# Where the second feed-forward's weights are transposed and split, and a shared pool of PSUM banks in the attention

### What does this kernel compute?

```python
# layer 0 feed-forward: 8 experts, capacity 256 rows, widths 512 -> 2048 -> 512
h = gelu(einsum('ecd,edf->ecf', dispatched, w1)); out = einsum('ecf,efd->ecd', h, w2)
# layer 1 attention: 4 x 32 heads of width 16, 512 queries x 512 context rows, rotary positions
logits = einsum('bqhd,bkhd->bhqk', q, k) * scale; softmax; @ v; @ Wout + bout
# layer 1 feed-forward: 16 experts, width 352
for e in range(16):
    g = h @ w_gate[e].T          # w_gate, w_up: 16 x 352 x 512
    u = h @ w_up[e].T
    out = silu(g) * u @ w_down[e].T      # w_down: 16 x 512 x 352
    y = y + cw[:, e:e+1] * out
```

### Which lines change?

`expert_turner` is taken out of both routing blocks. The raw weights of all 16 experts are now loaded and transposed inside the block of the first feed-forward's experts, two experts of layer 1 for each of layer 0, in 22 pieces (banks 6 and 7 in turn, the even ones copied out by ScalarE, the odd ones by VectorE) put between the matmuls; the transposed weights are stored whole to WR, 4352 floats a partition and expert. During the attention they come back in 128 tiles of 544 floats, GpSimd makes the high part (a copy in the fast format) and the low part (a subtraction), and both go to WX, whose layout is now high parts first. In the attention the pieces of the plan draw their bank from one pool of three (4, 6, 7), the one that is free longest, and wait for its former user; some pieces move to other steps, `weighted` does two heads on every step instead of four on every other, GpSimd's four operations on a rotated chunk are issued by step, and ScalarE's copies of parts come at other distances.

```diff
@@ ffn0_route / ffn1_route
-    turner = expert_turner(k, sb, sem, "t0", 0, TURNED, (4, 5))        # "t1", TURNED, E in ffn1_route
-        turner.sync_first(sp)
-        turner.sync_rest(sp)
-        turner.pool_set(pool)
-        turner.scalar(act, 0, turner.pairs)
-        turner.tensor(pe, 0, turner.pairs)
-        turner.vector(dve, 0, turner.pairs)
@@ ffn0_experts, sync
+        def load_raw(x, g):
+            if g % 3 == 2:
+                sp.dma_start(raw[:, 2, 0:GATE].rearrange("p (c f) -> p c f", c=DC),
+                             k.ins["L1_ffn_w_down"][bass.ds(x, 1)].rearrange("o (c p) f -> p (o c) f", p=P)).then_inc(s_raw[2], 16)
+            else:
...
+        def kept_and_next(e, g, more=True):
...
+            sp.wait_ge(done, pieces)
+            sp.dma_start(k.WR[bass.ds(x0, 1), :, at:at + n].rearrange("o p n -> p (o n)"), turned[:, g % 3, 0:n]).then_inc(s_kept[g % 3], 16)
+            if more:
+                load_raw(x1, g)
...
+                if first(e):
+                    if q < 3:
+                        load_raw(e, q)
+                else:
+                    for g in ((1, 2), (3, 4), (5,), ())[q]:
+                        kept_and_next(e - 1, g)
+                if q == 3:
+                    kept_and_next(e, 0)
@@ ffn0_experts, tensor
+        def turn_weights(e, p):
+            g, i = place_of(p)
+            if i == 0:
+                pe.wait_ge(s_raw[g % 3], e * 32 + 16 * (g // 3 + 1) if g % 3 == 2 else e * 64 + 32 * (g // 3 + 1))
+            if not first(e) or p >= 2:
+                if p % 2:
+                    pe.wait_ge(s_wV, e * TURNS + (p - 1) // 2)
+                else:
+                    pe.wait_ge(s_wA, e * TURNS + p // 2)
+            bank = PS[:, 6 + p % 2, :]
+            if g % 3 == 2:
+                for c in range(DC):
+                    last = pe.transpose(bank[0:FC[i], c * P:(c + 1) * P], raw[:, g % 3, c * F1 + i * P:c * F1 + i * P + FC[i]], ident[:, :])
+            else:
+                for f, m in enumerate(FC):
+                    last = pe.transpose(bank[:, f * P:f * P + m], raw[0:m, g % 3, f * D + i * P:f * D + (i + 1) * P], ident[0:m, 0:m])
+            last.then_inc(s_wT, 1)
...
             for j in range(PAIRS):
...
                 last.then_inc(s_h, 1)
+                turn_weights(e, at + 2 * j)
+                turn_weights(e, at + 2 * j + 1)
...
                 hidden(e, q)
                 output(e, q - 1)
+                turn_weights(e, 6 * q + 2)
+                turn_weights(e, 6 * q + 3)
@@ ffn0_experts, scalar (vector alike, with tensor_copy out of bank 7)
+        def weights_out(e, p):
+            g, i = place_of(p)
+            if i < 2 and (not first(e) or g >= 3):
+                act.wait_ge(s_kept[g % 3], e * 32 + g // 3 * 16)
+            act.wait_ge(s_wT, e * (2 * TURNS) + (p + 1))
+            if p + 1 in UPTO:
+                act.wait_ge(s_wV, e * TURNS + p // 2)
+            m, n, at = turned_piece(p)
+            act.activation(at, PS[0:m, 6, 0:n], ACT.Copy).then_inc(s_wA, 1)
@@ attention
+        def split_weights(w):
+            pool.wait_ge(s.wl[w % 3], 16 * (w // 3 + 1))
+            pool.tensor_copy(high[:, w % 3, :], low[:, w % 3, :]).then_inc(s.wh, 1)
+            pool.wait_ge(s.wh, w + 1)
+            pool.tensor_tensor(low[:, w % 3, :], low[:, w % 3, :], high[:, w % 3, :].bitcast(F32), ALU.subtract).then_inc(s.wd, 1)
...
+        def free_bank(kind, count):
+
+            if user_before[kind, count]:
+                other, before = user_before[kind, count]
+                pe.wait_ge(readers[other], before)
+            return bank(kind, count)
...
-        def weighted(g, t):
+        def weighted(g, t, half):
...
-            pe.wait_ge(s.P, TB * (GH * g + GH - 1) + t + 1)
-            for j in range(GH):
+            pe.wait_ge(s.P, TB * (GH * g + 2 * half + 1) + t + 1)
+            for j in range(2 * half, 2 * half + 2):
...
-                if n % GH < 2 and t % 2 == 1 and 0 <= n // GH - 1 < HEADS // GH:
-                    weighted(n // GH - 1, 2 * (n % GH) + t // 2)
+                if n % GH < 2 and 0 <= n // GH - 1 < HEADS // GH:
+                    weighted(n // GH - 1, 2 * (n % GH) + t // 2, t % 2)
...
-                for kind, *x in finished(step - 7):
+                for kind, *x in finished(step - 13):
+                    if kind == "y":
+                        middle_part(x[0])
+                for kind, *x in finished(step - 9):
                     if kind == "y":
                         high_part(x[0])
-                for kind, *x in finished(step - 10):
-                    if kind == "y":
-                        middle_part(x[0])
...
-                if n % GH == 3 and t == 1 and 0 <= n // GH - 1 < HEADS // GH:
-                    divided(n // GH - 1)
+                if n % GH == 0 and t == 2 and 0 <= n // GH - 2 < HEADS // GH:
+                    divided(n // GH - 2)
```

More of the change, by code:

```diff
@@ L733 @@
 WALL = 2 * WG + 2 * WD
-GUH, GUL, DNH, DNL = 0, WG, 2 * WG, 2 * WG + WD
-TURNED = 6
+WRAW = WG + WD
+GUH, DNH, GUL, DNL = 0, WG, WRAW, WRAW + WG
 TURNS = 2 * DC + len(FC)
[L739 to L830, removed]
@@ L833, in ffn0_route, with place_of @@
+GROUP = (DC, DC, len(FC), DC, DC, len(FC))
+UPTO = tuple(sum(GROUP[:g + 1]) for g in range(6))
+GATE, DOWN = DC * F1, len(FC) * D
+def place_of(p):
+    group = next(g for g in range(6) if p < UPTO[g])
+    return group, p - (UPTO[group] - GROUP[group])
 def ffn0_route(nc, k, sb, sem, blk):
@@ L939, in ffn0_experts @@
     eo = sb("eo", [P, HALVES, D])
-    ga = sb("ga", [P, 4, D])
+    raw, turned = sb("raw", [P, 3, DOWN]), sb("turned", [P, 3, DOWN])
+    ga = raw[:, :, :].rearrange("p s (n d) -> p (s n) d", d=D)
+    s_raw, s_kept = [sem(f"s2_raw{r}") for r in range(3)], [sem(f"s2_kept{r}") for r in range(3)]
+    s_wT, s_wA, s_wV, s_wset = (sem(f"s2_{n}") for n in ("wT", "wA", "wV", "wset"))
     s_w1, s_w2 = [sem(f"s_w1_{r}") for r in range(2)], [sem(f"s_w2_{r}") for r in range(2)]
@@ L978, in step @@
                 sp.dma_start(w2[:, q % 2], W2[bass.ds(e, 1), q * 512:(q + 1) * 512, :].rearrange("o (c p) d -> p (o c) d", p=P)).then_inc(s_w2[q % 2], 16)
+                if first(e):
[6 more added lines that the diff above has]
+                    kept_and_next(e, 0)
         every_expert(sp, step)
+        for g in range(1, 6):
+            kept_and_next(E0 - 1, g, g < 3)
+        for r in range(3):
+            sp.wait_ge(s_kept[r], 16 * 2 * E0)
     @block.gpsimd
@@ L984, in _ @@
         pool.sem_inc(s_eofree, 1)
+        pool.memset(turned[:, :, :], 0.0).then_inc(s_wset, 1)
         with pool.Fori(0, E0, 1) as e:
@@ L989, in _ @@
             pool.sem_inc(s_eofree, 1)
+        pool.wait_ge(s_wT, 2 * TURNS * E0)
         for t in range(T):
@@ L1114, in hidden_low, with weights_out @@
             dve.tensor_tensor(hl[:, q % 2, at, :], hf[:, j], hh[:, q % 2, at, :].bitcast(F32), ALU.subtract).then_inc(s_hl, 1)
+        def weights_out(e, p):
+            g, i = place_of(p)
+            if i < 2 and (not first(e) or g >= 3):
+                dve.wait_ge(s_kept[g % 3], e * 32 + g // 3 * 16)
+            dve.wait_ge(s_wT, e * (2 * TURNS) + (p + 1))
+            if p + 1 in UPTO:
+                dve.wait_ge(s_wA, e * TURNS + (p + 1) // 2)
+            m, n, at = turned_piece(p)
+            dve.tensor_copy(at, PS[0:m, 7, 0:n]).then_inc(s_wV, 1)
         w1_low(0, 0)
         rows_low(0)
+        dve.wait_ge(s_wset, 1)
         def step(e):
             for q in range(NQF):
+                at = 6 * q - 2 if q else 0
                 if q + 1 < NQF:
@@ L1322, in attention_plan, with used_by, piece_banks, split_ticks @@
         put(GH * g, -2, 1, "mt", g)
-        put(GH * g, 6, 3, "turn", g)
+        put(GH * g, 8, 0, "turn", g)
     return plan
+def used_by(kind, *x):
+    if kind == "y":
+        return kind, x[0] + 1
+    if kind in ("mt", "turn"):
+        return kind, x[0] + 1
+    if kind == "ctx":
+        return kind, KD * x[0] + x[1] + 1
+    if kind == "v":
+        return kind, TB * (2 * x[0] + x[1]) + x[2] + 1
+    return kind, TB * x[0] + x[1] + 1
+def piece_banks(plan, banks):
+    first, last = {}, {}
+    for step in sorted(plan):
+        for what in plan[step]:
+            first.setdefault(used_by(*what), step)
+            last[used_by(*what)] = step
+    held = {bank: (-10000, None) for bank in banks}
+    bank_of, user_before = {}, {}
+    for use in sorted(first, key=lambda u: (first[u], last[u])):
+        bank = min(banks, key=lambda k: held[k][0])
+        bank_of[use], user_before[use] = bank, held[bank][1]
+        held[bank] = (last[use] + (4 if use[0] == "y" else 2), use)
+    return bank_of, user_before
+SPLIT = 544
+NSPLIT = E1 * WRAW // SPLIT
+def split_ticks():
+    late = [n for n in range(HEADS - NH) if n % NH < 18 or n % NH in (20, 22, 24)]
+    return [(n, 0) for n in late] + [(n, t) for n in range(HEADS - NH, HEADS + 2) for t in (0, 2)]
 NY = 8
@@ L1351, in attention @@
```

(68 more changed lines are left out.)

113 lines of the change are left out of this document (77 added, 36 removed), and 2 rows, old and new, of the table n.

### What does the profiler show before the change?

One profiled execution on the slowest core, in us unless ns is written; L12 is line 12 of the kernel. 1 busy time (PEld: TensorE's weight loads), 2 busy tenths in 40 slices (PEclk: granted clock), 3 DMA queues, 4 the chain that ended last, 5 costly groups with the idle time before them and its releaser, 6 DMA issues. The chain is left out here.

```text
span 3043.7 us, 38007 instructions
## 1 busy us (share of the span) xinstructions
PE 2380.1 (78%) x11549; PEld 1607.6 (53%) x11550; DVE 1557.4 (51%) x2180; ACT 1266.9 (42%) x2058; POOL 1001.8 (33%) x730
## 2 busy tenths in 40 slices
PE   4777676644999972698898989655539999999996
PEld 2222222533999961233333333253329999999996
DVE  6999999533555545475564767353312222222221
ACT  4666653222554531466464655313313232332322
POOL 3788886120000012413022130007403333333332
PEclk7999999655999985799897999855559999999998
DMA  5021130368655633323222221138977777777644
GB/s 197 14 105 73 39 111 0 113 250 344 215 198 202 221 110 122 118 75 91 67 82 74 63 89 46 52 127 311 366 250 210 182 204 172 189 180 195 139 77 106
DMA packets 198075, 439.73 MB, mean 144 GB/s; under 512 B 24790, under 2 KB 62690, under 8 KB 191768
## 3 DMA queue, kind: packets, MB, share of 16 engines
q1 hardware_dynamic: 166104, 367.27, 35.7%
q0 software_dynamic: 31872, 71.26, 10.9%
HBM read 288.46 MB, written 154.09 MB: 145 GB/s over the span
## 5 line engine op out<-in xcount | busy, mean ns | idle before, releaser
L2019 PE MATMUL PS<-W,xh 128*128 x1792 | 456.6, 328 | 18.5 <-SPq L1962 18.5
L1663 DVE TENSOR_REDUCE mx<-PS 128x1 f32<-128x512 f32 x512 | 338.3, 687 | 242.7 <-PE PS L1471 242.2
L1590 ACT ACTIVATE PT<-PS 128x512 f32<-128x512 f32 x512 | 294.4, 596 | 257.6 <-PE PS L1480 254.6
L361 PE MATMUL PS<-hC,ident 128*128 128x512 f32 x512 | 273.2, 662 | 139.3 <-DVE hC L580 139.3
L1978 POOL DMA_INDIRECT Y<-ob,slots x112 | 177.1, 1581 | 461.7 <-ACT ob L2088 353.8
L2019 PEld LDWEIGHTS PS<-W,xh 128*128 128x128 f32 x1792 | 314.5, 188 | 18.9 <-issue 18.9
L254 POOL TENSOR_TENSOR dB<-Bt,du 128x1024 f32<-128x1024 f32 x128 | 300.4, 2362 | 68.1 <-DVE PS L573 66.3
L573 DVE TENSOR_TENSOR_SCAN PS<-PS,dB 128x1024 f32<-128x1024 f32 x128 | 293.8, 2295 | 27.5 <-ACT PS L486 13.2
L2019 PE MATMUL PS<-W,xl 128*128 x896 | 287.7, 321 | 0.0
L361 PEld LDWEIGHTS PS<-hC,ident 128*128 128x128 f32 x512 | 94.9, 202 | 302.6 <-DVE hC L580 222.1
L2088 ACT ACTIVATE ob<-PS,slots 128x512 f32<-128x512 f32 x112 | 77.2, 689 | 413.9 <-DMA Y<-ob,slots 207.7
(11 more groups left out here) (299 smaller groups left out, 4881.7 us busy)
## 6 DMA issues: line engine op xcount, KB each, us to landing
WX<-turnedt SPq DMA_DIRECT2D x16, 4352.0 KB, 15.4
W<-WX SPq DMA_DIRECT2D x272, 256.0 KB
w<-in_L_ffn_w_dram SPq DMA_DIRECT2D x64, 1024.0 KB, 7.5
HK<-parts SPq DMA_DIRECT2D x192, 128.0 KB, 1.8
kqT<-HK SPq DMA_DIRECT2D x128, 192.0 KB
Bt<-BCD SPq DMA_DIRECT2D x16, 1024.0 KB, 6.8
Ct<-BCD SPq DMA_DIRECT2D x16, 1024.0 KB, 4.8
rawdt<-in_L_ffn_w_down_dram SPq DMA_DIRECT2D x16, 704.0 KB, 18.2
```

The lines of the kernel that those rows point to most:

```text
L361: last = pe.matmul(PS[:, YB, :], ident[:, :], hC[:, g % 2, j, :], start=False, stop=(r % CB == CB - 1 and j == NP2 - 1))
L1590: act.activation(a.PT[:, n % PSLOT, t, :], PS[:, 2 + u % 2, :], ACT.Exp, scale=float(HD) ** -0.5).then_inc(s.P, 1)
L1663: dve.tensor_reduce(mx[:, g % 2, t, n % GH:n % GH + 1], PS[:, u % 2, :], AX.X, ALU.max).then_inc(s.mx, 1)
L2019: last = pe.matmul(PS[:, 1 + 2 * (u % 2) + x, 0:F1], a[:, u % 2, c, :], weight(slot, at + (x * DC + c) * F1, F1), start=(c == 0 and n == 0 ...
```

### How fast was the old version?

| | before |
|---|---|
| median of 3 runs | 3043.7 us (3043.18 to 3043.87) |
| profiled execution, its own time / span | 3045.38 / 3043.7 us |
| mean granted TensorE clock | 0.866 of full |
| PE busy | 2380.1 us (78%) |
| VectorE (DVE) busy | 1557.4 us (51%) |
| ScalarE (ACT) busy | 1266.9 us (42%) |
| GpSimd (POOL) busy | 1001.8 us (33%) |
| DMA, mean | 144 GB/s, 439.73 MB |

### Did it help?

The edit cost 6.5% of the run time.

The changed kernel takes 3242.5 us (median of 4 runs, 3236.1 to 3245.9) against 3043.8 before: ratio 1.065, 95% interval 1.063 to 1.067. It is 199 us slower, where 72 us faster was forecast.

The account below looks back on a forecast made before the run. The prediction took PE to bound the first experts' stage, with DMA second, and PE to be busy 574 of 650 us in the attention. Sum: 3043.7 - 147 (routing) + 85 (experts) - 10 (attention) = 2972 us, range 2895 to 3045.

Parts of the forecast that it names:

- The splitting: Attention: GpSimd's 256 split operations, about 1.2 us each, fit beside its 114 us; 107 MB more fit in share 0.23.
- The halved bursts: Attention's weighted sums: two heads at a time may take nearly as long as four, up to 100 us, about half hidden.
- The bank pool: Attention: should remove stalls like the 2.61 us one, after which PE ran at half clock; 40 to 60 us in all.
- Taking the transposes out of both routing stages: Both routing stages: the weight turning outlives the routing on the path; removing the tails gives back about 87 and 60 us.
- Putting them into the first experts: First experts' stage: 576 transposes at full clock add 69 us, late loads 16, so the stage costs 85 us.
- late loads: First experts' stage: DMA's 371 us stays under PE's 409, but close enough for late loads; 16 us added.
- second limit: First experts' stage: DMA moves about 69 MB, gets 70 MB more; at 375 GB/s that is 371 us, under PE's 409.
- The reverse case: Whole kernel: experts' stage DMA-bound with late loads (+125), halved bursts cost full 100 us, no stall saved: 3122 us; slower 0.10.

### Why was the prediction wrong?

**The main cause of the 199 us is the attention, 210.8 us longer from its first to its last logits matmul, and in it two things that the change added: the splitting of the second feed-forward's weights, and the halving of the bursts that multiply probabilities and values.** Taken away one after the other they measure 85.0 us for the halving (872.2 to 787.2 us of attention with bursts of four heads again) and 200.2 us for the splitting (787.2 to 587.0 with loads, GpSimd's operations and stores of the weight tiles left out as well). What the halving costs without the splitting was not measured. With both gone the attention is 74.4 us shorter than before the change, and the whole kernel takes 2947.7 us.

**The splitting was put at nothing, and this is the step that failed.** The forecast compared sums: 256 GpSimd operations at about 1.2 us beside 114 us of other work, and 107 MB beside a DMA share of 0.23, and found that they fit. The sums were near enough (a tile's two operations took 0.64 and 1.34 us; DMA's share rose to 0.49 in the first 96 heads and 0.61 in the last 32), and neither GpSimd nor DMA was full. What it left out is that each tile is a chain of load, copy, subtraction and store over a ring of three buffers, spread over the queues of SyncE and GpSimd, which also carry the row maxima, the heads' loads and the rotation. In the last 32 heads there are two tiles a head, and the last 64 tiles came 4.8 us apart, since each load waited on SyncE's queue for a store issued only one tick before it. These 32 heads took 281.2 us where they had taken 131.4. Putting the store's issue ahead of the load's, two statements exchanged and no byte changed, brought the tiles to 3.7 us, the 32 heads to 223.4 us and the kernel to 3173.0: this part of the cause is shown.

**How the rest of the splitting's cost comes about is only partly settled.** With bursts of four and the store first, 141 us of it are left in the attention (728.3 against 587.0), 54 in the first 96 heads and 87 in the last 32. One tile a head, evenly, gave back 25 us of the kernel's time. The row maxima sent from another queue gave 9, within the scatter of the runs, and there the last tile's store still left 43 us after the last logits and held up the next block. Both together gave no more than the even spacing alone. In that last kernel PE's waits for the maxima were gone, and in the first 96 heads PE waited for ScalarE (77.1 us), ScalarE for GpSimd (62.1) and GpSimd for tiles (203.1). One such chain was followed through the trace; that the sums of these waits hang together in the same way is likely, not shown. Slower instructions are ruled out: the row maximum (687 ns) and the Exp (596 ns) took as long with the splitting as without. Whether the waits would vanish without GpSimd's work, or whether the bytes slow the attention by themselves, was not tried.

**The halved bursts: mechanism right, size wrong.** The forecast said that two narrow matmuls side by side may take nearly as long as four, up to 100 us in all, of which slack would hide about half. The trace shows 0.98 us for two heads against 0.99 for four, 125 us for the 128 extra bursts; with bursts of four again the attention was 85.0 us and the kernel 77 us faster. Where PE set the pace almost nothing was hidden (60 of 63 us paid in heads 32 to 95); in the last 32 heads, which wait for weight tiles anyway, 6 of 31.

**The bank pool: direction right, size low.** Forecast were 40 to 60 us from stalls before PE's short pieces and the clock after them. With bursts of four and no splitting the attention took 587.0 us against 661.4 before. In heads 0 to 95 PE idled 27 us instead of 66, and its busy time fell from 464 to 427 us with the granted clock at 0.98 instead of 0.92: half of the gain is shorter busy time for the same matmuls. That kernel holds the moved pieces and the new order of GpSimd's steps as well; the pool wasn't measured by itself.

**Taking the transposes out of both routing stages: right.** Forecast were 87 and 60 us; the first experts begin 87.8 us earlier, and the time from the attention's last logits to the last stage's first product fell by 55.6 us. The routing alone gave 62.7 of this second part (300.6 to 237.9 us); 7.0 were lost again at the attention's end, where the next block waited for the last weight tiles.

**Putting them into the first experts: the transposes right, the late loads far too low.** Forecast were 85 us, 69 of PE's time and 16 for late loads; it was 135.9. With the raw loads cut down to a row or two the stage fell by 45.0 us and the kernel by 40, and there PE's busy time was 72.1 us above before, 0.125 us for each of 576 transposes at a granted clock of 0.98: close to the estimate. With the full loads PE's busy time grew by 88.9 us, 17 of them because the clock fell to 0.94, and its idle time by 47 us, 43 of them waits for raw weights: 64 us for late loads and their after-effects instead of 16. The forecast had called DMA the second limit; but a stage in which PE is busy 90% of the time and the transfers take 80% of theirs did not overlap them fully with one buffer for each kind of raw weight. Moving the turning thus took 87.8 + 55.6 us off the path and put 135.9 on it: the move itself won 7.5 us, so that the attention decided the outcome.

**The reverse case was priced, but without the part that decided it.** The forecast's worst sum, 3122 us, held the experts' stage at +125 us and the halving at 100 without a gain from the bank pool, but no cost for the splitting; the measured time lies 120 us beyond it. A part set at zero in the sum was set at zero in the worst case too.

### What carries over to other kernels?

Work that "fits beside" a busy stage by its sum still has to be laid along the queues it uses: take the ring's depth, the landing times of its load and store, and write down the time from one tile to the next, and when the last tile leaves; then look at what else stands in those in-order queues behind each wait. Issue what is ready before what has to wait: exchanging two DMA issues was worth 69 us here. Matmuls that run side by side on separate columns cost PE the time of one, so they should not be split over more steps for evenness.

### What did the runs show of the hardware?

- Two heads' matmuls on 32 columns each held PE for 0.98 us, four for 0.99 (512 columns, f32; the granted clock was 1.00 around the measured pair).
- In the last 32 heads of the changed kernel a 272 KB store from SBUF to DRAM took 3.6 us (median) from issue to landing and a load of the same size 3.1 us. With SyncE waiting for each store before it issued the next load, the last 64 tiles came 4.8 us apart, and 3.7 us with the store issued first.
- The granted clock was 0.76 over the last 32 heads of the changed kernel, in which PE was idle for 117 of 281 us, and was 0.98 in the attention without splitting, where it idled for 27 of 454.
- A transpose of up to 128 x 128 f32 between other matmuls added 0.125 us to PE's busy time at a granted clock of 0.98 (raw loads cut down); with full loads, waits and a clock of 0.94, the stage's busy time grew by 0.154 us for each, the slower matmuls around it included.
